# Attention context carried to the output projection by VectorE block transposes and a division there

## The chip, the cores and the metric

One Trainium2 chip, one core. The time is device microseconds of one launch, the median of the runs of one kernel. A core has a matmul array (TensorE, PE in the rows), VectorE (DVE), ScalarE (ACT), GpSimd (POOL) and SyncE (SP), which here only issues transfers. Each engine works through its own list in order, and the lists meet in semaphores.

## What is computed

One transformer layer on x of shape (4, 1024, 256) in float32: normalise, causal attention with 16 heads of width 16, normalise its result and add it to x; then normalise, a gated feed-forward of width 1024 with Hadamard transforms folded into its weights, normalise, add.

```python
q, k, v = ...                                   # (4, 16, 1024, 16) each
scores = einsum('bhqd,bhkd->bhqk', q, k) / 4    # causal
attn = softmax(where(causal, scores, -inf))
ctx = einsum('bhqk,bhkd->bhqd', attn, v)
ctx = ctx.transpose(0, 2, 1, 3).reshape(4, 1024, 256)
o = einsum('bnd,cd->bnc', ctx, W_O) + b_O
x = x + layernorm(o)
x = x + layernorm(ffn(layernorm(x)))
```

## The kernel before

A sequence of 1024 tokens is worked in two halves of 512 tokens, (b, a) with b the sequence and a the half, so there are eight halves. In each half the 16 heads go in four quads of four heads. The steps of a half, with the names that the program gives them:

- "sa" and "row": scores of each query tile on the array, and their row maxima on VectorE, for the whole sequence ahead of its use. A sequence costs VectorE many full-width reads of PSUM here.
- "st" and "exp": the scores again, transposed (keys on partitions), with the maxima folded in; ScalarE takes the exponential into `probs`.
- "pv": `probs` times the values. Each head's value tile is 32 columns wide: 16 values, a column of ones that gives the softmax's denominator, and 15 columns that nobody reads. Four heads stand side by side in the array, so the result of a quad is one PSUM tile of 128x512: head h has partitions 32h to 32h+31, its 16 context rows first, its denominator in row 16; the columns are the 512 tokens. Two PSUM tiles, V0 and V1, take the quads in turn.
- "ctx copy" (L964, ScalarE): the tile to SBUF. This frees V0 or V1.
- "ct" (L1325, array): four 128x128 transposes, tokens onto partitions. "ctx norm" (L1113, L1116, VectorE): reciprocal of the 16 denominators and one multiplication, into the tile `y`.
- after four quads, "cn" (L1333, array): four 128x128 transposes for each pair p of token tiles, features back onto partitions; "cn copy" (L971, ScalarE) into one tile `ctx_nT`; "wo" (L1341, array): four matmuls with W_O. p is 0 and 1.
- "wo add" (L1124), sums, "lna add" (L1142), sums again on VectorE and roots on GpSimd, "x2" on ScalarE, "x2t" (L1348, array): the chain to the feed-forward.
- "gu" (L1361) and "dn" (L1375): the feed-forward's matmuls; "tanh" (L992, ScalarE), "gate" (L1158) and "up" (L1166) on VectorE stand between them.

Six further PSUM tiles, X0 to X5, serve everything but pv. A step on the array takes the next free one and the engine that reads the result gives it back.

The order on every engine is set ahead of the launch by a planner in the program. It has a due time for each step (`WINDOWS`, `AT_ENDS`), an estimated duration (`took`), and what each step has to wait for (`follows`); it fills each engine with the step that is due first among those that could start soon. So steps of two halves and of two sequences are interleaved on the array: while one half's scores run, the other's feed-forward fills in. Some kinds keep their own order (`IN_ORDER`).

W_O is loaded to `wo` with one transfer of 128 partitions, early on, behind the two vectors `scale_dp` and `bo` ("s load", L746 to L748).

## Time and profile before

| | |
|---|---|
| time, median of 3 runs | 952.44 us (952.38 to 952.52) |
| the profiled execution | 951.24 us, its span 949.4 us |
| array (PE) | 97% of the span, 4912 matmul records |
| VectorE | 70% |
| ScalarE | 52% |
| GpSimd | 23% |
| clock of the array | full in every slice but the last |
| transfers | mean 72 GB/s |

The span is cut by the trace at the first and last instruction; the profiled execution is 1.8 us longer than its span, and 1.2 us shorter than the median of the runs. A float32 matmul shows as two records, each of which streams its columns; records overlap their neighbours, so what an array step costs is the distance from its start to the next step's start. A line of the program (L1325) is a step's name in the rows.

### The profile page before, as it was taken

The numbers are of one execution on the slowest core, as the hardware profiler recorded it, in microseconds if no ns is written. First come the engines' busy times: TensorE is split into PE (matmuls) and PEld (weight loads), VectorE is DVE, ScalarE is ACT, GpSimd is POOL, SyncE is SP. The second block draws the span as 40 slices with busy tenths as digits, with TensorE's granted clock in tenths as the row PEclk, the third lists the DMA queues.
The fourth block names the chain that finished last, engine by engine and source line by source line (L and its number), as shares of the span: only waits on it lengthen the run. The fifth ranks groups of instructions, "written<-read, shape, count | busy, mean of one in ns | idle before, by whom it ended". The sixth has DMA issues, their size and how long they took to land.

```text
span 949.4 us, 14382 instructions
## 1 busy us (share of the span) xinstructions
PE 920.1 (97%) x4912; PEld 466.3 (49%) x4912; DVE 662.2 (70%) x1848; ACT 494.0 (52%) x1067; POOL 214.6 (23%) x347
## 2 busy tenths in 40 slices
PE   6999999999999999999999999999999999999996
PEld 3444444435554654446454473445554465334745
DVE  5589896677886777678887686577897675762441
ACT  2355563655555266655664436564664636667321
POOL 3533320120321122222131123021131113111302
PEclk9999999999999999999999999999999999999998
DMA  8990701142210003571120205160220001000000
GB/s 249 296 286 31 226 2 34 35 134 53 62 35 2 1 23 99 175 226 53 46 73 1 68 12 167 48 186 3 62 85 1 1 2 46 1 2 1 12 11 23
DMA packets 72863, 68.17 MB, mean 72 GB/s; under 512 B 9171, under 2 KB 72275, under 8 KB 72787
## 3 DMA queue, kind: packets, MB, share of 16 engines
q1 hardware_dynamic: 72246, 66.72, 23.5%
q8 instruction: 40, 0.66, 0.3%
q10 hardware_dynamic: 544, 0.52, 0.2%
q14 instruction: 33, 0.27, 0.1%
HBM read 37.47 MB, written 29.36 MB: 70 GB/s over the span
## 4 chain that ended last, share of the span: by engine, by line
PE 86%; DVE 6%; ACT 2%; issue 2%; DMA 2%; SPq 1%; POOL 0%; POOLq 0%; DVEq 0%; ACTq 0%
PE psum_X L1361 24%; PE psum_V L1315 13%; PE psum_X L1296 12%; PE psum_X L1268 12%; PE psum_X L1375 12%; DVE row_max L1046 3%; PE psum_X L1341 3%; PE psum_X L1232 3%; PE psum_X L1200 1%; PE psum_X L1325 1%; DMA wug<-w_up_t 1%; ACT probs L955 1%; PE psum_X L1249 1%; PE psum_X L1333 1%; PE psum_X L1210 1%
## 5 line engine op out<-in xcount | busy, mean ns | idle before, releaser
L955 ACT ACTIVATE probs<-psum_X 128x512 f32<-128x512 f32 (+3 forms) x768 | 332.2, 497 | 195.5 <-PE psum_X L1296 188.8
L1361 PE MATMUL psum_X<-late,wug 128*128 128x512 f32 x512 | 255.1, 599 | 1.6 <-ACT late L984 1.4
L1052 DVE CUSTOM_DVE_ANT_0 psum_X<-psum_X,mask 128x128 f32<-128x128 f32 (+3 forms) x384 | 184.0, 504 | 66.4 <-PE psum_X L1268 64.1
L1268 PE MATMUL psum_X<-k_stack,q_stack 96*128 96x512 bf16 (+3 forms) x768 | 216.9, 327 | 3.3 <-DVE row_max L1046 0.9
L1296 PE MATMUL psum_X<-q_stack,k_stack 99*128 99x512 bf16 (+3 forms) x768 | 213.4, 327 | 2.7 <-DVE row_max L1046 0.3
L875 POOL TENSOR_SCALAR_AFFINE_SELECT probs<-probs 128x512 f32<-128x512 f32 x128 | 81.9, 640 | 415.7 <-ACT probs L955 415.6
L1049 DVE TENSOR_REDUCE row_max<-psum_X 128x1 f32<-128x512 f32 x192 | 131.3, 684 | 29.5 <-PE psum_X L1268 29.1
L1315 PE MATMUL psum_V<-probs,v_ones 128*32 128x512 f32 (+3 forms) x1536 | 143.7, 491 | 0.6 <-ACT probs L955 0.2
L1296 PEld LDWEIGHTS psum_X<-q_stack,k_stack 99*128 99x128 bf16 x768 | 71.4, 97 | 116.0 <-issue 49.3
L1375 PE MATMUL psum_X<-wd,hT 128*128 128x256 f32 x512 | 126.1, 380 | 0.9 <-DVE hT L1166 0.9
L1268 PEld LDWEIGHTS psum_X<-k_stack,q_stack 96*128 96x128 bf16 x768 | 71.0, 98 | 111.6 <-issue 65.8
L1361 PEld LDWEIGHTS psum_X<-late,wug 128*128 128x128 f32 x512 | 90.7, 190 | 57.7 <-issue 39.4
L1046 DVE TENSOR_REDUCE row_max<-psum_X 128x1 f32<-128x512 f32 (+3 forms) x152 | 91.3, 652 | 29.2 <-PE psum_X L1274 23.4
L1375 PEld LDWEIGHTS psum_X<-wd,hT 128*128 128x128 f32 x512 | 95.0, 189 | 19.1 <-issue 1.7
L1315 PEld LDWEIGHTS psum_V<-probs,v_ones 128*32 128x32 f32 x1536 | 41.3, 109 | 84.6 <-issue 62.8
L992 ACT ACTIVATE late<-psum_X,scales_ug 128x512 f32<-128x512 f32 x64 | 44.0, 688 | 69.4 <-PE psum_X L1361 69.2
L1158 DVE SCALAR_TENSOR_TENSOR late<-late,psum_X 128x512 f32<-128x512 f32 x64 | 43.6, 682 | 39.7 <-ACT late L992 39.4
L1166 DVE TENSOR_TENSOR hT<-late,psum_X 128x512 f32<-128x512 f32 x64 | 43.9, 686 | 28.8 <-PE psum_X L1361 28.0
L868 POOL TENSOR_TENSOR parts<-rest,parts 128x512 bf16<-128x512 f32 x32 | 37.1, 1158 | 83.7 <-DVE parts L1106 83.6
L1052 DVE DVE_READ_ACCUMULATOR2_ANT row_max<- 128x1 f32 x384 | 53.8, 140 | 0.0
L1341 PE MATMUL psum_X<-wo,late 128*128 128x256 f32 x128 | 30.8, 384 | 0.4 <-ACT late L971 0.2
L997 ACT ACTIVATE ffn_raw<-psum_X 128x512 f32<-128x512 f32 x16 | 9.6, 600 | 41.1 <-PE psum_X L1375 41.1
(96 smaller groups left out, 699.3 us busy)
## 6 DMA issues: line engine op xcount, KB each, us to landing
k_stack<-k_scratch SPq DMA_DIRECT2D x30, 384.0 KB, 4.6
q_stack<-q_scratch SPq DMA_DIRECT2D x24, 384.0 KB, 4.8
q_scratch<-parts SPq DMA_DIRECT2D x16, 384.0 KB, 3.3
k_scratch<-parts SPq DMA_DIRECT2D x16, 384.0 KB, 3.0
xr<-x SPq DMA_DIRECT2D x8, 512.0 KB, 3.8
q_scratch<-parts SPq DMA_DIRECT2D x16, 256.0 KB, 3.5
k_scratch<-parts SPq DMA_DIRECT2D x16, 256.0 KB, 3.1
out<-xr SPq DMA_DIRECT2D x16, 256.0 KB, 2.1
```

Source lines behind the costliest of these rows:

```text
L875: nc.gpsimd.affine_select(out=tile, in_=tile, compare_op=ALU.is_ge, fill=0.0, base=0, pattern=[[0, QUAD], [1, P]], channel_multiplier=-1). ...
L955: nc.scalar.activation(probs[:, slot, h, columns], src[:, columns], ACT.Exp, scale=DH ** -0.5)\
L992: nc.scalar.activation(tanh_g[:, jt % 2], psum[place(*step)[0]][:], ACT.Tanh, scale=scales_ug[:, JT + jt:JT + jt + 1])\
L1046: nc.vector.tensor_reduce(of[:, i % 2, columns], src[:, 0:heads * keys].rearrange("p (h n) -> p h n", h=heads), AX_X, ALU.max).then_inc(ps ...
L1049: nc.vector.tensor_reduce(row_max0[:, i % 2, column:column + 1], src[:, 0:keys], AX_X, ALU.max)\
L1052: nc.vector.tensor_tensor_reduce(src[:, 0:keys], src[:, 0:keys], mask[:, CH - keys:CH], 1.0, MASKED, ALU.add, ALU.max, row_max[:, i % 2, c ...
L1268: last = nc.tensor.matmul(dst[:, keys * i:keys * (i + 1)], q_stack[0:KS, a, head + i, P * qt - CH * a:P * (qt + 1) - CH * a], k_stack[0:KS ...
L1296: nc.tensor.matmul(dst[:, columns], k_stack[0:KM, head, P * kt:P * (kt + 1)], q_stack[0:KM, a, head, columns], start=True, stop=True).then ...
L1315: last = nc.tensor.matmul(psum[bank][32 * h:32 * (h + 1), columns], v_ones[:, kt, col:col + 32], probs[:, slot, h, columns], start=(kt == ...
L1341: last = nc.tensor.matmul(dst[:, D * i:D * (i + 1)], ctx_nT[:, at:at + P], wo[:, c, :], start=(c == 0), stop=(c == DT - 1))
L1361: last = nc.tensor.matmul(psum[bank][:], wug[:, c, j0:j0 + P], x2T[:, c, :], start=(c == 0), stop=(c == DT - 1))
L1375: last = nc.tensor.matmul(psum[bank][:, D * i:D * (i + 1)], hT[:, jt, P * t:P * (t + 1)], wd[:, jt, :], start=(jt == 0), stop=(jt == JT - 1))
```

## The change

- "ctx copy", "ct", "ctx norm", "cn" and "cn copy" are gone. Nothing of the context goes through the array or through ScalarE any more.
- "turn", one per quad, VectorE: a transpose of each 32x32 block of the PSUM tile into `turned` (this gives V0 or V1 back), reciprocal of 16 denominators per partition, and a multiplication. After the block transpose partition 32h+i holds, for head h, token i of each of 16 blocks, with that token's 16 values and its denominator side by side. The even quad of a pair is scaled in place, and the odd quad is scaled into the 16 columns beside it that held what nobody reads.
- "back", one per pair of quads, VectorE: block transpose of the pair's tile into `ctx_nT`. It is now features by tokens, with the features in an order of its own: 32h + 16i + w for value w of head h in quad i of the pair.
- `wo` is loaded in that order: "o load", eight transfers of 16 partitions, after "k first" of the third group, in place of one transfer in "s load".
- "wo" waits for `ctx_ready`, once per half. `attn` holds its sum; it shares memory with `turned`, and `ctx_nT` with `y`. So "turn" of quad 0 waits for "lna add" of the half before, and the first "back" of a half for its "x2t".
- `turn` and `back` keep their own orders in VectorE's list. Some due times and one slack (ScalarE's) are other numbers.

The planner's numbers, as an example: ScalarE's slack and one due time, then the steps.

```diff
-SLACK = {"PE": 58.0, "ACT": 128.0, "DVE": 64.0, "Pool": 205.0, "SP": 1152.0}
+SLACK = {"PE": 58.0, "ACT": 205.0, "DVE": 64.0, "Pool": 205.0, "SP": 1152.0}
-    ("context", 3, 0): (0.003, 0.245), ("ffn", 3, 0): (0.388, 1.461), ("project", 3, 0): (-0.640, -0.510),
+    ("context", 3, 0): (-0.140, 0.102), ("ffn", 3, 0): (0.388, 1.461), ("project", 3, 0): (-0.684, -0.554),
...
-        context = [("ct", b, a, quad) for quad in range(QUADS)]
-        for p in range(TC // 2 + 1):
-            context += [("cn", b, a, p)] if p < TC // 2 else []
-            context += [("wo", b, a, p - 1)] if p else []
-        put("context", b, a, context)
+        put("context", b, a, [("wo", b, a, p) for p in range(TC // 2)])
...
-            needed.append(("ctx copy", b, n // QUADS, n % QUADS) if n >= 0 else ("ctx copy", b - 1, 1, QUADS + n))
+            needed.append(("turn", b, n // QUADS, n % QUADS) if n >= 0 else ("turn", b - 1, 1, QUADS + n))
...
+    if kind == "turn":
+        needed = [("pv", b, a, rest[2], len(PAIRS[a]) - 1)]
+        if rest[2] == 0 and not first:
+            needed.append(("lna add",) + before)
+        return needed + ([("back", b, a, 0)] if rest[2] == 2 else [])
+    if kind == "back":
+        return [("turn", b, a, 2 * rest[2] + 1)] + ([] if first or rest[2] else [("x2t",) + before + (DT - 1,)])
...
-                    sp.dma_start(wo[:], w_o_t.rearrange("(t p) c -> p t c", p=P)).then_inc(scales_loaded, 16)
+                if kind == "o load":
+                    of_head = w_o_t.rearrange("(pair two h w) c -> two h w pair c", two=2, h=QUAD, w=DH)
+                    for h in range(QUAD):
+                        for i in range(2):
+                            at = 32 * h + DH * i
+                            sp.dma_start(wo[at:at + DH], of_head[i, h]).then_inc(wo_loaded, 16)
...
-                if kind == "ctx norm":
+                if kind == "turn":
                     b, a, quad = rest_
-                    heads = src[:].rearrange("p (t h w) -> p t h w", t=TC, h=QUAD)
+                    bank, before = accumulator(b, a, quad)
+                    dve.wait_ge(products, products_of(b, a, quad, KEY_TILES[a][-1]))
                     if quad == 0 and (b, a) != (0, 0):
+                        dve.wait_ge(dve_done, residual_ready)
+                    if quad == 2:
+                        dve.wait_ge(ctx_ready, DT * half(b, a) + 1)
+                    nc.vector.transpose(turned[:, quad % 2], psum[bank][:]).then_inc(psum_taken[bank], 1)
+                    dve.wait_ge(psum_taken[bank], before + 1)
+                    blocks = turned[:, quad % 2].rearrange("p (t w) -> p t w", w=32)
+                    done = step_done(nc.vector.reciprocal(rden[:, quad % 2], blocks[:, :, DH]))
+                    dve.wait_ge(dve_done, done)
+                    both = turned[:, 0].rearrange("p (t i w) -> p t i w", i=2, w=DH)[:, :, quad % 2]
+                    ctx_scaled = step_done(nc.vector.tensor_tensor(both, blocks[:, :, 0:DH],
+                                                                   rden[:, quad % 2].unsqueeze(2).broadcast_to((P, CH // 32, DH)),
+                                                                   ALU.mult))
+                if kind == "back":
+                    b, a, c = rest_
+                    if c == 0 and (b, a) != (0, 0):
                         wait_filled(dve, "x2t", *half_before(b, a), DT - 1)
-                    dve.wait_ge(psum_filled[bank], before + 1)
-                    done = step_done(nc.vector.reciprocal(rden[:], heads[:, :, :, DH]))
-                    dve.wait_ge(dve_done, done)
...
+                    dve.wait_ge(dve_done, ctx_scaled)
+                    nc.vector.transpose(ctx_nT[:, c], turned[:, 0]).then_inc(ctx_ready, 1)
...
-                if kind == "ct":
...
-                if kind == "cn":
...
                 if kind == "wo":
                     b, a, p = rest_
-                    wait_taken(pe, "cn", b, a, p)
+                    if (b, a, p) == (0, 0, 0):
+                        pe.wait_ge(wo_loaded, 16 * 2 * QUAD)
+                    if p == 0:
+                        pe.wait_ge(ctx_ready, DT * (half(b, a) + 1))
```

The order that results, at three places. First the array's list at the end of the last half's attention, before: the last pv, a 128x128 transpose group of ct (L1325), eight of cn (L1333), and the two groups of wo (L1341) with dn between them.

```order
L1315 MATMUL psum_V<-probs,v_ones 32x256 x4
L1315 MATMUL psum_V<-probs,v_ones 32x128 x4
L1361 MATMUL psum_X<-late,wug 128x512
L1325 MATMUL psum_X<-ident,late 128x128 x4
L1361 MATMUL psum_X<-late,wug 128x512 x2
L1333 MATMUL psum_X<-ident,late 128x128 x8
L1361 MATMUL psum_X<-late,wug 128x512
L1341 MATMUL psum_X<-wo,late 128x256 x4
L1375 MATMUL psum_X<-wd,hT 128x256 x2
L1341 MATMUL psum_X<-wo,late 128x256 x4
L1375 MATMUL psum_X<-wd,hT 128x256 x30
L1348 MATMUL psum_X<-ident,late 128x128 x8
```

The same place of the changed kernel (L1309 is pv, L1342 gu, L1322 wo, L1356 dn, L1329 x2t).

```order
L1309 MATMUL psum_V<-probs,v_ones 32x256 x4
L1309 MATMUL psum_V<-probs,v_ones 32x128 x4
L1342 MATMUL psum_X<-late,wug 128x512 x3
L1322 MATMUL psum_X<-wo,late 128x256 x8
L1342 MATMUL psum_X<-late,wug 128x512
L1356 MATMUL psum_X<-wd,hT 128x256 x32
L1329 MATMUL psum_X<-ident,late 128x128 x8
```

The transposes are gone, both groups of wo stand together, and the last gu is behind them, right ahead of dn.

VectorE's list at that place, before: gate and up of the feed-forward, one ctx norm (L1113, L1116), gate and up again, and then the two wo adds with their sums.

```order
L1113 RECIPROCAL rden<-psum_X 128x16
L1116 TENSOR_TENSOR late<-psum_X,rden 128x4x64
L1158 SCALAR_TENSOR_TENSOR late<-late,psum_X 128x512
L1166 TENSOR_TENSOR hT<-late,psum_X 128x512
L1124 TENSOR_TENSOR late<-psum_X,bo 128x512
L1019 BN_STATS stats_lna<-late 128x6 x2
L1124 TENSOR_TENSOR late<-psum_X,bo 128x512
L1019 BN_STATS stats_lna<-late 128x6 x2
L1022 BN_AGGR mv_lna<-stats_lna 128x2 x4
```

The same place of the changed kernel (L1098 to L1104 is turn, L1112 back, L1152 gate, L1160 up, L1118 wo add).

```order
L1098 STREAM_TRANSPOSE late<-psum_V 128x512
L1101 RECIPROCAL rden<-late 128x16
L1104 TENSOR_TENSOR late<-late,rden 128x16x16
L1112 STREAM_TRANSPOSE late<-late 128x512
L1152 SCALAR_TENSOR_TENSOR late<-late,psum_X 128x512
L1118 TENSOR_TENSOR late<-psum_X,bo 128x512
L1002 BN_STATS stats_lna<-late 128x6 x2
L1118 TENSOR_TENSOR late<-psum_X,bo 128x512
L1002 BN_STATS stats_lna<-late 128x6 x2
L1160 TENSOR_TENSOR hT<-late,psum_X 128x512
L1005 BN_AGGR mv_lna<-stats_lna 128x2 x4
```

Two instructions have become four, and the last "up" (L1160), for which dn waits, has moved behind both wo adds.

VectorE's list in the first half's attention, before (L1046 is the row maxima, L1103 and L1106 split a projection into bf16 parts):

```order
L1046 TENSOR_REDUCE row_max<-psum_X 128x1 x11
L1113 RECIPROCAL rden<-psum_X 128x16
L1116 TENSOR_TENSOR late<-psum_X,rden 128x4x64
L1019 BN_STATS stats_ln<-xa 128x6 x4
L1022 BN_AGGR mv_ln<-stats_ln 128x2 x4
L1046 TENSOR_REDUCE row_max<-psum_X 128x1 x5
L1103 TENSOR_TENSOR rest<-psum_X,parts 128x512
```

And of the changed kernel (L1029 is the row maxima, L1043 joins two of them, L1086 splits):

```order
L1029 TENSOR_REDUCE row_max<-psum_X 128x1 x11
L1098 STREAM_TRANSPOSE late<-psum_V 128x512
L1101 RECIPROCAL rden<-late 128x16
L1104 TENSOR_TENSOR late<-late,rden 128x16x16
L1029 TENSOR_REDUCE row_max<-psum_X 128x1 x2
L1002 BN_STATS stats_ln<-xa 128x6 x4
L1005 BN_AGGR mv_ln<-stats_ln 128x2 x4
L1029 TENSOR_REDUCE row_max<-psum_X 128x1 x3
L1098 STREAM_TRANSPOSE late<-psum_V 128x512
L1101 RECIPROCAL rden<-late 128x16
L1104 TENSOR_TENSOR late<-late,rden 128x16x16
L1043 TENSOR_TENSOR row_max<-row_max 128x16
```

A transpose is added at each quad, and the second quad's follows after five maxima: it was held back by ct before.

## Rows read from the trace of the kernel before

**Rows 1.** The page: busy us, share, instructions; the chain by engine; one transfer (us to landing).

```profile
PE 920.1 (97%) x4912; PEld 466.3 (49%) x4912; DVE 662.2 (70%) x1848; ACT 494.0 (52%) x1067; POOL 214.6 (23%) x347
...
PE 86%; DVE 6%; ACT 2%; issue 2%; DMA 2%; SPq 1%; POOL 0%; POOLq 0%; DVEq 0%; ACTq 0%
...
k_stack<-k_scratch SPq DMA_DIRECT2D x30, 384.0 KB, 4.6
```

**Rows 2.** Busy time by stretch: us, then each engine's busy us (instructions).

```profile
75.00:140.00 65.00, 62.30 (x404) 28.91 (x406) 61.28 (x142) 39.03 (x91) 20.87 (x32) 1.00 0.31 94
345.00:450.00 105.00, 105.00 (x553) 50.47 (x554) 79.17 (x233) 62.74 (x129) 23.70 (x34) 1.00 0.41 128
685.00:720.00 35.00, 33.12 (x218) 17.11 (x217) 30.59 (x102) 23.55 (x57) 12.26 (x23) 1.00 0.20 58
```

The columns are PE, PEld, DVE, ACT, POOL, then the array's granted clock, the transfers' share and GB/s.

**Rows 3.** Timeline of the array around two groups of ct: start us, us, step.

```profile
161.34 0.38 PE L1268 MATMUL psum_X<-k_stack,q_stack 96*128 96x512 bf16 x1
161.56 0.22 PE L1274 MATMUL psum_X<-mask,ident 128*128 128x128 bf16 x1
161.71 0.63 PE L1325 MATMUL psum_X<-ident,late 128*128 128x128 f32 x4
162.17 0.60 PE L1296 MATMUL psum_X<-q_stack,k_stack 99*128 99x512 bf16 x2
...
186.65 0.38 PE L1296 MATMUL psum_X<-q_stack,k_stack 99*128 99x512 bf16 x1
186.87 0.61 PE L1325 MATMUL psum_X<-ident,late 128*128 128x128 f32 x4
187.32 1.02 PE L1361 MATMUL psum_X<-late,wug 128*128 128x512 f32 x2
```

**Rows 4.** Groups by line and shape: records, busy us, mean ns, idle before and who ended it.

```profile
L1325 PE MATMUL psum_X<-ident,late 128*128 128x128 f32 x128 | 19.7, 276 | 0.7 <-ACT late L964 0.2 <-DVE row_max L1049 0.2
...
L964 ACT ACTIVATE late<-psum_V 128x512 f32<-128x512 f32 x32 | 19.3, 602 | 22.5 <-PE psum_V L1315 22.4
...
L971 ACT ACTIVATE late<-psum_X 128x512 f32<-128x512 f32 x16 | 9.6, 597 | 24.9 <-PE psum_X L1341 18.2 <-PE psum_X L1333 6.7
...
L1113 DVE RECIPROCAL rden<-psum_X 128x16 f32<-128x16 f32 x32 | 8.1, 255 | 13.9 <-PE psum_X L1325 13.2 <-PE psum_X L1348 0.4
...
L1116 DVE TENSOR_TENSOR late<-psum_X,rden 128x256 f32<-128x256 f32 x32 | 13.6, 424 | 1.1
...
L1103 DVE TENSOR_TENSOR rest<-psum_X,parts 128x512 f32<-128x512 f32 x32 | 21.8, 681 | 5.8 <-ACT parts L933 5.6
...
L1106 DVE CAST parts<-rest 128x512 bf16<-128x512 f32 x32 | 18.1, 564 | 1.1
```

**Rows 5.** Timeline: SyncE's issues after the early loads, and the array step that reads them.

```profile
54.04 3.03 SPq L779 DMA_DIRECT2D k_stack<-k_scratch  x4
...
67.34 0.60 PE L1268 MATMUL psum_X<-k_stack,q_stack 96*128 96x512 bf16 x2
```

**Rows 6.** Timeline from the last half's cn to its x2t.

```profile
877.25 1.04 PE L1333 MATMUL psum_X<-ident,late 128*128 128x128 f32 x8
...
878.12 1.02 PE L1361 MATMUL psum_X<-late,wug 128*128 128x512 f32 x2
...
881.71 1.97 PE L1341 MATMUL psum_X<-wo,late 128*128 128x256 f32 x8
883.51 13.11 PE L1375 MATMUL psum_X<-wd,hT 128*128 128x256 f32 x60
883.71 0.69 DVE L1124 TENSOR_TENSOR late<-psum_X,bo 128x512 f32<-128x512 f32 x1 [1.33 <-PE psum_X L1341]
884.44 0.75 DVE L1019 BATCH_NORM_STATS2 stats_lna<-late 128x6 f32<-128x256 f32 x2
...
892.66 2.07 ACT L977 ACTIVATE late<-xr,shift_lnx,rstd_lnx 128x256 f32<-128x256 f32 x4 [2.31 <-POOL shift_lnx L828]
...
896.46 1.04 PE L1348 MATMUL psum_X<-ident,late 128*128 128x128 f32 x8
```

More of the change, by code:

```diff
@@ L78 @@
     "xt": "PE", "q": "PE", "ckv": "PE", "k": "PE", "v": "PE", "sa": "PE", "mt": "PE", "st": "PE", "pv": "PE",
-    "ct": "PE", "cn": "PE", "wo": "PE", "x2t": "PE", "gu": "PE", "dn": "PE", "wq": "PE", "wug": "PE", "wd": "PE",
-    "xt copy": "ACT", "hi": "ACT", "ckv copy": "ACT", "v copy": "ACT", "exp": "ACT", "ctx copy": "ACT",
-    "cn copy": "ACT", "x2": "ACT", "x2t copy": "ACT", "tanh": "ACT", "dn copy": "ACT", "out norm": "ACT",
+    "wo": "PE", "x2t": "PE", "gu": "PE", "dn": "PE", "wq": "PE", "wug": "PE", "wd": "PE",
+    "xt copy": "ACT", "hi": "ACT", "ckv copy": "ACT", "v copy": "ACT", "exp": "ACT", "x2": "ACT", "x2t copy": "ACT", "tanh": "ACT", "dn copy": "ACT", "out norm": "ACT",
     "wq copy": "ACT", "wug scale": "ACT", "wd scale": "ACT", "minus": "ACT",
     "ln1 sums": "DVE", "ln1 norm": "DVE", "mid": "DVE", "row": "DVE", "join": "DVE", "cut": "DVE",
-    "ctx norm": "DVE", "wo add": "DVE", "lna sums": "DVE", "lna add": "DVE", "lnx sums": "DVE", "gate": "DVE",
+    "turn": "DVE", "back": "DVE", "wo add": "DVE", "lna sums": "DVE", "lna add": "DVE", "lnx sums": "DVE", "gate": "DVE",
     "up": "DVE", "dn sums": "DVE",
@@ L220, in bank_given_back @@
     name = {"xt copy": "xt", "ckv copy": "ckv", "v copy": "v", "row": "sa", "cut": "mt", "exp": "st",
-            "ctx norm": "ct", "cn copy": "cn", "wo add": "wo", "x2t copy": "x2t", "dn copy": "dn",
+            "wo add": "wo", "x2t copy": "x2t", "dn copy": "dn",
             "wq copy": "wq", "wug scale": "wug", "wd scale": "wd"}.get(kind)
@@ L409, in chain_after @@
     if kind == "pv":
-        return [("ctx copy",) + rest[:3]] if rest[3] == len(PAIRS[rest[1]]) - 1 else []
-    if kind == "ct":
-        return [("ctx norm",) + rest]
+        if rest[3] < len(PAIRS[rest[1]]) - 1:
+            return []
+        return [("turn",) + rest[:3]] + ([("back",) + rest[:2] + (rest[2] // 2,)] if rest[2] % 2 else [])
     if kind == "wo":
@@ L424, in chain_after @@
     return [(kind + " scale",) + rest] + ([(kind + " fold",) + rest] if kind == "wd" else [])
-IN_ORDER = ("exp", "row", "hi", "mid", "low", "tanh", "gate", "up", "mask", "ctx norm", "wo add", "max load", "out",
+IN_ORDER = ("exp", "row", "hi", "mid", "low", "tanh", "gate", "up", "mask", "turn", "back", "wo add", "max load", "out",
             "store", "wug scale", "wd fold", "add", "cut", "x2", "dn copy")
@@ L1127, in _ @@
                     for t in (2 * p, 2 * p + 1):
[L1128 removed]
+                        last = moments("lna", TC * a + t, attn[:, t, :])
                     y_summed = step_done(last)
```

105 lines of the change are left out of this document (30 added, 75 removed), and 4 rows, old and new, of tables (ENGINE, kind).

## The prediction, made before the changed kernel ran

> **What bounds the kernel now.** The page comes first: the array is busy 97% of the span, VectorE 70%, ScalarE 52%, and the chain that ends last is 86% array [rows 1]. The array's records have modelled ends and overlap, so 97% alone proves little. Two further views settle it. Busy time by stretch: from 345 to 450 us the array is busy in all of 105.00 us, with VectorE at 79.17 [rows 2]. And the timeline shows the array streaming: 512 bf16 columns take 0.22 us from start to start (161.34 to 161.56), and the steps of two halves follow each other without a gap [rows 3]. So a microsecond of array work that goes is a microsecond of time, as long as the others keep up. The same view of stretches shows where they may not. From 75 to 140 us, where the first half's context is worked among the row maxima, VectorE is busy 61.28 of 65 us and the array 62.30; from 685 to 720 us, the context of half (3, 0), it is 30.59 of 35, and the array has 1.9 us idle [rows 2]. There, and there only, VectorE is the second bound.
>
> **The array's part.** A group of ct starts at 161.71 and its successor at 162.17; the other runs from 186.87 to 187.32 [rows 3]. That is 0.45 us for four transposes, and 32 groups of them make 14.4 us. The eight transposes of cn run from 877.25 to 878.12 [rows 6], 0.87 us, eight times 7.0 us. Together 21.4 us. The record's length (276 ns [rows 4]) isn't the price, because records overlap: 192 of them by length would be 53 us. The Trainium skill (TensorE: Matmul & The Clock Gate, Part 4) gives a transpose on the array about 275 ns in one kernel's context; the length here agrees, the spacing does not, and by its figure the sum would be some 31 us larger, and the time about 905 us.
>
> **Waits ahead of the transposes.** Ahead of 161.71 stands a step of 128 bf16 columns that started at 161.56 and by the spacing above needs 0.06 us: the array stood 0.09 us until the group could go. Ahead of 186.87 nothing is lost (186.65 plus 0.22) [rows 3]. The mean, 0.05 us, for 32 groups of ct and 8 of cn makes 2.0 us; the ends are 0 and 3.8. I take 2.0. The tile switch between pv and the rest stays: 96 stretches of pv in the array's list in both kernels.
>
> **ScalarE** loses 32 copies of 602 ns and 16 of 597 ns, 28.9 us [rows 4]. It is busy 52%, and mostly waits for the array, so I give this nothing.
>
> **VectorE's part.** "turn" has the reciprocal (255 ns) and the multiplication (424 ns) of ctx norm with the same number of elements [rows 4], so only the block transpose of 128x512 from PSUM is new. No row shows one. The nearest that reads a whole PSUM tile takes 681 ns (L1103), and I take that. "back" goes from SBUF to SBUF: between 564 ns (L1106, which writes bf16) and 681 ns, taken as 620 [rows 4]. Below these ends nothing is plausible, since both rows already are plain passes over 512 elements; above, nothing in the trace excludes twice as much (a rival, below). Per half: 4 x 0.68 + 2 x 0.62 = 4.0 us, eight halves 32 us, so VectorE goes from 662 to 694 us, 74% of the new span. Where it lands:
> The four halves with a = 1 are in stretches such as 345 to 450 us, where VectorE has 26 us idle: 4.0 more are hidden. Cost 0.
> The first half: 61.3 + 4.0 = 65.3 us of VectorE's work in a stretch of 65. It can't get shorter although the array's work there drops by 2.9 (21.4 + 2.0, an eighth). The gain of 2.9 is lost and 0.3 more: cost 3.2, between 0 (if the planner pushes row maxima out, as the list's earlier second turn hints) and 4.0.
> The halves (1, 0), (2, 0), (3, 0): 30.6 + 4.0 = 34.6 of 35 us, so at full packing 0.4 of the 2.9 is left: cost up to 2.5 each, at best 0. Before, VectorE at 87% of this stretch came with 1.9 us of array idle, so packing is not free, but rows can move into neighbouring stretches with room. I take 1.0 each, 3.0 in all.
>
> **The end.** In the changed list both wo groups stand together, then one gu, then dn; and the last "up", for which dn waits, stands behind both wo adds on VectorE. Let S be the time at which the array has streamed the second wo. The wo add starts 0.2 later (883.71 against 883.51), with its sums ends at S + 1.7 (0.73 + 0.75), and up (0.69, as any pass over a PSUM tile) at S + 2.4. The array has one gu, 0.86 without the overlap [rows 6]. So it idles about 1.5 us; the ends are 0 and 2.3. The chain to x2t is late by up's 0.7 at most: before, x2 ended at 894.73 and x2t ran at 896.46 [rows 6], 1.7 spare, and now the idle time and three more dn steps are ahead of x2t too. Cost 0. Between the last pv and the first wo stand three gu, 2.6 us, against turn and back, 1.36 + 0.62 and some 0.3 for their waits: hidden, just. If VectorE starts turn a gate late, 0.4 is paid.
>
> **SyncE's part.** Eight issues in place of one, put between the maxima's first loads and the stores of the second half's keys. Four issues there take 3.03 us [rows 5], so eight take 6.1 us, and all that follows is late by up to that: the stores and the loads of q_stack and k_stack. The last load is issued by 57.07, lands 4.6 us later [rows 1], and the array first reads at 67.34: 5.7 us of slack. Cost 0, at worst 0.4. The first wo, for which W_O is needed, is some 70 us on.
>
> **The new waits.** turn stands at the head of VectorE's list until its last pv is done; row maxima, gates and ups queue behind it, and the array waits for the X tiles that these give back. V0 or V1 used to be freed by ScalarE within 0.6 us of pv; but the quad after next is the first to need it, a whole quad of scores later. In the sum: 0, since the planner puts turn where pv is due to be over; its upper end is a rival. turn of quad 0 waits for lna add of the half before, which is in VectorE's own list ahead of it.
>
> **Sum.** -21.4 - 2.0 + 3.2 + 3.0 + 1.5 = -15.7 us. The profiled execution would go from 951.24 to 935.5 (span 949.4 to 933.7); against the median of the runs, 952.44, it is 936.7 us.
>
> **Rivals.**
> 1. All of VectorE's work is hidden: the list's order was worked out anew with it in place. -23.4 plus 0 to 1.5 for the end: 929 to 930.5. For it: VectorE still has a quarter of the span idle. Against: the two dense stretches.
> 2. turn holds up VectorE's list. If each of 32 turns makes the array idle 0.3 us, 9.6 us are given back: 946.3. For it: the two dense stretches have no slack for a wait at the head. Against: four or five X tiles stand between. It would cancel the whole gain only at 0.5 us a turn.
> 3. The block transpose costs twice a plain pass, 1.3 us. VectorE then has 4.0 us more again in each half: the first stretch has 69.3 us of work for 65 (cost 7.2), the three others 38.6 for 35 (cost 2.9 + 3.6 each, 19.5), the end 0.6 more (2.1): -23.4 + 28.8 = +5.4, 957.8 us, slower. The gain is gone from about 1.25 us a transpose on. No row shows the operation, so no row excludes it; what speaks against it is that every plain pass over 512 elements is within 564 to 681 ns. The Trainium skill is of two minds: VectorE: DVE Perf Modes (The three transpose paths) has 311 ns for 128x128, four of which are 1.24 us and this rival; Vector Engine (DVE) Microarchitecture Reference (section 3.8) says it sustains one element per cycle per lane, which is a plain pass. No run here shows it yet.
> 4. The array's work is not what ends last, and the freed spacing fills with waits for ScalarE and VectorE: about 950. The 105.00 of 105 us speaks against.
>
> **How the numbers follow.** Forecast 0.53 (932 to 942), rival 1 0.20, rival 2 0.17, rival 3 0.05, rival 4 0.03, anything else 0.02. The range takes in rival 1 and most of rival 2: 928.5 to 945.5, which leaves out rival 3, rival 4 and the upper end of 2. 0.2% is 1.9 us, about what a measurement of this kernel can tell from no change. Faster by more: forecast, rival 1, rival 2 but for its far end, half of 4, 0.90. Within: 0.03. Slower: rival 3 and the far end of 2, 0.07.
>
> **What would show it.** Array busy about 899 us; no 128x128 transposes but those of xt, x2t and mt. The transpose from PSUM at 0.65 to 0.70 us a record, VectorE near 694 us, ScalarE near 465. In the first 140 us VectorE at 95% or more, and the array with more idle time than the 2.7 us of before. At the end an idle of 1.5 us ahead of dn, released by up. The prediction is wrong if the transposes take over 1 us, if the waits for turn's successors exceed 5 us in all, or if the dense stretches show no added idle time.

## The result, and the profile after

| | before | changed |
|---|---|---|
| median | 952.41 us (951.66 to 953.82, 8 runs) | 947.94 us (943.72 to 949.66, 8 runs) |
| ratio | | 0.9941, 95% interval 0.9926 to 0.9956 |
| the profiled execution, its span | 951.24, 949.4 | 944.07, 942.3 |

Faster by 0.6%, 4.5 us, where 15.7 were forecast. The changed kernel also spreads more: its executions had mean clocks of the array from 0.986 (949.66 us) to 0.995 (944.07, the profiled one), while the kernel before stays at 0.995 to 0.998.

The page of the changed kernel answers to [rows 1]. Busy us, share and instructions first, then the chain by engine:

```profile
PE 905.6 (96%) x4720; PEld 445.4 (47%) x4720; DVE 691.2 (73%) x1896; ACT 465.9 (49%) x1019; POOL 215.2 (23%) x347
...
PE 80%; DVE 11%; ACT 3%; issue 3%; DMA 1%; SPq 1%; POOL 1%; POOLq 0%; DVEq 0%; ACTq 0%
```

192 array records fewer, 29.0 us of VectorE more, 28.1 of ScalarE fewer. But VectorE's share of the chain has gone from 6% to 11%. The new operations, by line and shape (records, busy us, mean ns, idle before), against [rows 4]:

```profile
L1098 DVE STREAM_TRANSPOSE late<-psum_V 128x512 f32<-128x512 f32 x32 | 22.8, 711 | 3.6 <-PE psum_V L1309 3.1
...
L1104 DVE TENSOR_TENSOR late<-late,rden 128x256 f32<-128x256 f32 x32 | 14.3, 448 | 1.1
...
L1112 DVE STREAM_TRANSPOSE late<-late 128x512 f32<-128x512 f32 x16 | 11.3, 706 | 0.2
```

The same three stretches as [rows 2], then two thin places, each with the stretch behind it (us, busy us of PE, PEld, DVE, ACT, POOL; granted clock, transfers):

```profile
75.00:140.00 65.00, 61.19 (x387) 25.99 (x386) 60.21 (x137) 36.85 (x91) 21.28 (x33) 1.00 0.31 97
345.00:450.00 105.00, 104.74 (x546) 49.22 (x545) 82.38 (x242) 59.72 (x125) 23.96 (x34) 1.00 0.41 128
685.00:720.00 35.00, 31.94 (x210) 16.22 (x204) 29.25 (x89) 19.12 (x50) 12.61 (x23) 0.95 0.20 58
484.00:489.00 5.00, 3.24 (x22) 1.59 (x16) 4.50 (x16) 3.73 (x10) 2.84 (x6) 0.98 0.00 1
489.00:492.00 3.00, 3.00 (x4) 0.91 (x4) 0.00 (x0) 1.70 (x4) 0.76 (x2) 0.50 0.51 174
705.00:710.00 5.00, 2.89 (x20) 1.22 (x22) 4.90 (x16) 3.94 (x11) 3.58 (x7) 1.00 0.00 0
711.00:714.00 3.00, 3.00 (x16) 2.33 (x13) 1.70 (x8) 1.08 (x4) 0.63 (x1) 0.50 0.03 5
```

Two things are new. From 484 to 489 and from 705 to 710 us the array is busy some 3 of 5 us. And behind each stands a stretch at a clock of 0.50, 1.2 GHz in place of 2.4, which the kernel before has only in its last slice. What that costs is in one step, ckv of sequence 3 (the projection ahead of its keys and values), four float32 records of 512 columns, here and then in the kernel before:

```profile
488.66 3.63 PE L1226 MATMUL psum_X<-xT,wdkv 128*128 128x512 f32 x4 [0.78 <-ACT xT L925]
```

```profile
490.45 1.98 PE L1232 MATMUL psum_X<-xT,wdkv 128*128 128x512 f32 x4 [0.39 <-DVE row_max L1052]
```

The second place in the timeline, array, VectorE, ScalarE and GpSimd together (start us, us; idle time before in brackets):

```profile
701.96 5.77 ACT L953 ACTIVATE probs<-psum_X 128x128 f32<-128x128 f32 x16 [2.14 <-PE psum_X L1290]
...
702.48 2.04 DVE L1136 SCALAR_TENSOR_TENSOR xr<-late,rstd_lna,xr 128x256 f32<-128x256 f32 x4
...
704.78 0.39 PE L1262 MATMUL psum_X<-k_stack,q_stack 96*128 96x512 bf16 x1
...
704.92 1.40 DVE L1002 BATCH_NORM_STATS2 stats_lnx<-xr 128x6 f32<-128x256 f32 x4
705.01 2.73 PE L1290 MATMUL psum_X<-q_stack,k_stack 99*128 99x384 bf16 x11
...
706.81 0.23 POOL L815 TENSOR_SCALAR var_eps_lnx<-mv_lnx 128x4 f32<-128x4 f32 x1 [1.16 <-DVE mv_lnx L1005]
707.13 1.04 POOL L818 TENSOR_TENSOR rstd_lnx<-var_eps_lnx,minus_half 128x4 f32<-128x4 f32 x1
...
708.67 1.41 POOL L873 TENSOR_SCALAR_AFFINE_SELECT probs<-probs 128x512 f32<-128x512 f32 x2
...
709.46 2.08 PE L1309 MATMUL psum_V<-probs,v_ones 128*32 128x512 f32 x16 [1.72 <-POOL probs L873]
709.51 0.60 DVE L1043 TENSOR_TENSOR row_max<-row_max 128x16 f32<-128x16 f32 x1
```

Eleven scores (L1290) stand in a row in the array's list, each waiting for ScalarE (L953) to free a tile. Then pv (L1309) waits for a mask (L873) that stands behind lnx root (L815, L818) in GpSimd's list, and lnx root waits for VectorE's sums (L1002). The same stage in the kernel before, VectorE's lines and then the array's:

```profile
705.58 0.16 DVE L1060 TENSOR_TENSOR row_max<-row_max 128x16 f32<-128x16 f32 x1
...
707.56 2.12 DVE L1142 SCALAR_TENSOR_TENSOR xr<-late,rstd_lna,xr 128x256 f32<-128x256 f32 x4
...
709.80 1.40 DVE L1019 BATCH_NORM_STATS2 stats_lnx<-xr 128x6 f32<-128x256 f32 x4
```

```profile
707.96 0.34 PE L1268 MATMUL psum_X<-k_stack,q_stack 96*128 96x128 bf16 x2
...
711.05 0.34 PE L1268 MATMUL psum_X<-k_stack,q_stack 96*128 96x384 bf16 x1
...
712.11 0.45 PE L1268 MATMUL psum_X<-k_stack,q_stack 96*128 96x512 bf16 x2
```

Here the array's list has scores for the row maxima of the next quad (L1268) among the others. That quad is open because VectorE has finished the one ahead of it by lna add (L1142): join, which puts two sets of maxima together (L1060), and cut, which splits the result into bf16 parts. In the changed list, with turn and back in between, join (L1043) and cut stand behind lnx sums (L1002), and so the array has nothing but scores for ScalarE while the residual chain runs. This is read from the lists and the timeline; no run moves join and cut alone. The other thin place, at the end of half (1, 1), is alike: ten such scores, and behind them two waits, 0.44 us for VectorE ahead of xt (transposes of x) and 0.78 us for ScalarE ahead of ckv.

**Where the time went.** For each pair of neighbouring array records I took the distance of their starts, less the columns that the first streams (2.4 a ns for bf16, 1.2 for float32, a quarter of the time for pv's 32-column tiles). That splits the profiled execution in streaming and idle time. Streaming: 858.2 us before, 837.8 after, -20.4. Idle: 75.9 before, 89.2 after, +13.3, of which 3.4 is the slow clock (two stretches of 3.4 us, at half speed). Sum -7.1, and the spans differ by 7.1. By stretch the idle time grew:

| us | what | idle before | after | my sum's cost |
|---|---|---|---|---|
| 0 to 67 | head | 7.1 | 7.8 | 0 |
| 67 to 140 | half (0, 0) | 13.7 | 14.6 | 3.2 |
| 140 to 267 | half (0, 1) | 9.1 | 12.5 | 0 |
| 347 to 496 | half (1, 1) | 10.4 | 14.3, 1.7 of it clock | 0 |
| 575 to 716 | half (2, 1) | 13.1 | 15.0, 1.7 of it clock | 0 |
| 267 to 347, 496 to 575, 716 to 794 | halves (1, 0), (2, 0), (3, 0) | 11.7 | 12.7 | 3.0 |
| 794 to 896 | half (3, 1), end | 8.1 | 10.7 | 1.5 |
| from 896 | last feed-forward | 2.6 | 1.5 | 0 |

The stretches are the same times in both kernels, though the changed one is 7 us ahead by the end. Cut at each kernel's own x2t instead, the growth of the halves (0, 1), (1, 1) and (2, 1) is 3.5, 3.4 and 1.0, that of (1, 0), (2, 0) and (3, 0) together 2.1, and that of half (3, 1) 1.9.

### The profile page after: what moved, and what is told of

It reads as the page before. It is cut to its first block, busy times and chain, and to the rows that moved or that the text cites. A ratio compares the mean times of both kernels' runs of the same rounds, so it can differ in the third digit from the quotient of the medians.

```text
span 942.3 us, 13919 instructions
## 1 busy us (share of the span) xinstructions
PE 905.6 (96%) x4720; PEld 445.4 (47%) x4720; DVE 691.2 (73%) x1896; ACT 465.9 (49%) x1019; POOL 215.2 (23%) x347
## 4 chain that ended last, share of the span: by engine, by line
PE 80%; DVE 11%; ACT 3%; issue 3%; DMA 1%; SPq 1%; POOL 1%; POOLq 0%; DVEq 0%; ACTq 0%
PE psum_X L1342 22%; PE psum_V L1309 13%; PE psum_X L1356 11%; PE psum_X L1262 11%; PE psum_X L1290 10%; DVE row_max L1029 4%; PE psum_X L1226 3%; PE psum_X L1322 3%; ACT probs L953 2%; PE psum_X L1194 1%; DMA wug<-w_up_t 1%; PE psum_X L1204 1%; PE psum_X L1329 1%; DVE xr L1136 1%; DVE psum_X L1035 1%
## 5 line engine op out<-in xcount | busy, mean ns | idle before, releaser
L953 ACT ACTIVATE probs<-psum_X 128x512 f32<-128x512 f32 (+3 forms) x768 | 328.9, 498 | 224.4 <-PE psum_X L1290 214.6
L1342 PE MATMUL psum_X<-late,wug 128*128 128x512 f32 x512 | 257.2, 601 | 1.7 <-ACT late L967 1.1
L1290 PE MATMUL psum_X<-q_stack,k_stack 99*128 99x512 bf16 (+3 forms) x768 | 212.2, 327 | 5.0 <-ACT probs L953 0.9
L873 POOL TENSOR_SCALAR_AFFINE_SELECT probs<-probs 128x512 f32<-128x512 f32 x128 | 82.7, 648 | 416.6 <-ACT probs L953 416.4
L1309 PE MATMUL psum_V<-probs,v_ones 128*32 128x512 f32 (+3 forms) x1536 | 144.1, 492 | 2.5 <-POOL probs L873 1.7
L1032 DVE TENSOR_REDUCE row_max<-psum_X 128x1 f32<-128x512 f32 x192 | 131.3, 684 | 20.2 <-PE psum_X L1262 19.4
L1290 PEld LDWEIGHTS psum_X<-q_stack,k_stack 99*128 99x128 bf16 x768 | 71.4, 97 | 123.4 <-issue 48.6
L1356 PE MATMUL psum_X<-wd,hT 128*128 128x256 f32 x512 | 125.9, 381 | 2.3 <-DVE hT L1160 2.3
L1342 PEld LDWEIGHTS psum_X<-late,wug 128*128 128x128 f32 x512 | 89.9, 190 | 59.2 <-issue 38.9
L1029 DVE TENSOR_REDUCE row_max<-psum_X 128x1 f32<-128x512 f32 (+3 forms) x152 | 91.0, 651 | 24.6 <-PE psum_X L1268 20.3
L1356 PEld LDWEIGHTS psum_X<-wd,hT 128*128 128x128 f32 x512 | 94.6, 190 | 21.1 <-issue 4.1
L1309 PEld LDWEIGHTS psum_V<-probs,v_ones 128*32 128x32 f32 x1536 | 41.8, 109 | 83.8 <-issue 63.3
L1152 DVE SCALAR_TENSOR_TENSOR late<-late,psum_X 128x512 f32<-128x512 f32 x64 | 43.7, 682 | 36.3 <-ACT late L975 36.1
L1160 DVE TENSOR_TENSOR hT<-late,psum_X 128x512 f32<-128x512 f32 x64 | 43.7, 683 | 27.7 <-PE psum_X L1342 27.2
L931 ACT ACTIVATE parts<-psum_X 128x512 bf16<-128x512 f32 x32 | 18.6, 598 | 30.7 <-PE psum_X L1226 26.8
```

The costliest lines, as they stand in the source:

```text
L873: nc.gpsimd.affine_select(out=tile, in_=tile, compare_op=ALU.is_ge, fill=0.0, base=0, pattern=[[0, QUAD], [1, P]], channel_multiplier=-1). ...
L953: nc.scalar.activation(probs[:, slot, h, columns], src[:, columns], ACT.Exp, scale=DH ** -0.5)\
L1029: nc.vector.tensor_reduce(of[:, i % 2, columns], src[:, 0:heads * keys].rearrange("p (h n) -> p h n", h=heads), AX_X, ALU.max).then_inc(ps ...
L1032: nc.vector.tensor_reduce(row_max0[:, i % 2, column:column + 1], src[:, 0:keys], AX_X, ALU.max)\
L1152: nc.vector.scalar_tensor_tensor(out=tanh_g[:, jt % 2], in0=tanh_g[:, jt % 2], scalar=1.0, in1=src[:], op0=ALU.add, op1=ALU.mult).then_inc ...
L1290: nc.tensor.matmul(dst[:, columns], k_stack[0:KM, head, P * kt:P * (kt + 1)], q_stack[0:KM, a, head, columns], start=True, stop=True).then ...
```

## Experiments

Theory A, my prediction's: VectorE's added work is what costs. Theory B: the order of the lists, made anew for it, is. Both have the clock on top. The medians below stand beside the kernel before on the same chip (952.5 to 953.8 us); the ratios carry the comparison.

**One side alone, in either order.** In the kernel before, most of the array's transposes go:

```diff
-                    for t in range(TC):
+                    for t in range(1):
                         last = nc.tensor.transpose(dst[:, P * t:P * (t + 1)], ctx_raw[:, i % 2, P * t:P * (t + 1)], ident[:])
...
-                    for i in range(2):
-                        for c in range(DT):
+                    for i in range(1 if (b, a) != (0, 0) else 2):
+                        for c in range(1 if (b, a) != (0, 0) else DT):
```

> The kernel before with 138 of its 192 transposes of the context left out on the array (one of four in each ct; one of four in each cn, but for the first half), so its output is not the reference's; VectorE and ScalarE do all that they did, on other data. It prices the array's part of the change alone. If the array is what ends last and the spacing of 0.113 us is the price, 138 x 0.113 = 15.6 us go: 936.8 us. If the freed time fills with waits for VectorE or ScalarE (the other theory: VectorE was already the second bound before anything was added), no more than half of it comes: 944 us or more.

Measured 943.49 us, ratio 0.989 (0.9874 to 0.9907): 10.3 of 15.6 us. That is between the two expectations. A third is lost with nothing added anywhere; idle time rises from 75.9 to 82.3 us.

In the changed kernel VectorE's transposes shrink:

```diff
-                    nc.vector.transpose(turned[:, quad % 2], psum[bank][:]).then_inc(psum_taken[bank], 1)
+                    nc.vector.transpose(turned[:, quad % 2, 0:width], psum[bank][:, 0:width]).then_inc(psum_taken[bank], 1)
...
-                    nc.vector.transpose(ctx_nT[:, c], turned[:, 0]).then_inc(ctx_ready, 1)
+                    nc.vector.transpose(ctx_nT[:, c, 0:width], turned[:, 0, 0:width]).then_inc(ctx_ready, 1)
```

> The changed kernel with VectorE's block transposes cut from 512 to 32 columns in all halves but the first (28 from PSUM, 14 from SBUF), so its output is not the reference's; order, waits and all other work stay. VectorE is rid of about 42 x 0.64 = 27 us. Theory A: VectorE's added work is what ate the gain, in the stretches between the second wo and x2t of each half with a = 1, and the idle array there brought the clock falls: then the time drops by 7 to 12 us, to 936 to 941, and the granted clock is as before the change (0.995 or more). Theory B: VectorE's load is hidden, and the new order of the array's list (both wo together, nothing left to fill the time until x2t) is what costs: then it stays within 2 us of the changed kernel, 946 to 950.

Measured 943.90 us, 0.9892 (0.9874 to 0.9909), between the two theories. But its profiled execution has the idle time of the changed kernel, 89.2 us, in the same places. Up to 5.1 us of it is slow clock (10.2 us at half speed), 3.4 in the changed kernel, so the other waits are 84.1 against 85.8 us. The first thin place of this kernel, where the changed kernel has the same step at 484.86:

```profile
484.59 1.93 PE L1292 MATMUL psum_X<-q_stack,k_stack 99*128 99x256 bf16 x8 [0.29 <-DVE row_max L1032]
486.96 0.66 PE L1215 MATMUL psum_X<-ident,xa 128*128 128x128 f32 x4 [0.44 <-DVE row_max L1035]
488.40 1.19 PE L1228 MATMUL psum_X<-xT,wdkv 128*128 128x512 f32 x1 [0.78 <-ACT xT L925]
```

The same rows with the same idle times. VectorE has 19.4 us less to do (691.2 to 671.8 below), not the 27 expected, because the short transposes still take 0.21 us each:

```profile
PE 906.1 (96%) x4720; PEld 445.5 (47%) x4720; DVE 671.8 (71%) x1896; ACT 466.0 (49%) x1019; POOL 214.9 (23%) x347
```

So theory A fails for this order, but for some 1.7 us: what the array waits for is hardly the transposes' time. Its executions are at 0.992 to 0.996, the changed kernel's at 0.986 to 0.995, and most of the better median goes with that. Why lighter transposes spare clock falls is open.

The array's transposes back in the changed kernel:

```diff
+                    for extra in range(12):
+                        at = P * (extra % TC)
+                        nc.tensor.transpose(dst[:, at:at + P], ctx_nT[:, 0, at:at + P], ident[:])
```

> The changed kernel with 24 needless array transposes a half put back ahead of the wo groups (12 each, into the tile that wo then overwrites), 192 in all, so that the array has its old count of work and VectorE keeps its new work. If the array ends last everywhere: 192 x 0.113 = 21.7 us more, 969.6. If VectorE sets the pace in stretches around wo, part of these lie in idle time, and busy stretches may spare a clock fall: 958 to 966.

Measured 967.88 us, 1.0142 (1.0118 to 1.0166): 19.2 us above the changed kernel by the ratios (1.0142 - 0.9941, of 953.8 us). The array's price was right. The new lists with all the old array work are thus 1.4% slower than the kernel before.

VectorE's load alone in the kernel before:

```diff
+                    for extra in range(1 + quad % 2):
+                        at = 2 * quad + extra
+                        dve.wait_ge(dve_done, step_done(nc.vector.tensor_reduce(spare[:, at:at + 1], src[:], AX_X, ALU.max)))
                     done = step_done(nc.vector.reciprocal(rden[:], heads[:, :, :, DH]))
```

> The kernel before with VectorE's new load alone: six needless passes over a PSUM tile of 128x512 a half (a maximum each, 0.69 us, as long as a block transpose) ahead of the reciprocals of ctx norm, 48 in all, 33 us. The array's list and its work stay. If VectorE's load is hidden in this order: 953 to 955. If the load itself is what ate the gain, as my prediction had it in the dense stretches: 957 to 962.

Measured 979.47 us, 1.0273 (1.0256 to 1.0289): 26.5 us for 31.4 us more of VectorE's work (662.2 to 693.6), outside both expectations. The array's waits in it (line, releaser: us in total, times, longest):

```profile
PE psum_X L1337 <- DVE late L1120: 9.5, 8, 1.5
...
PE psum_X L1300 <- DVE late L1120: 2.2, 3, 1.2
PE psum_X L1272 <- DVE late L1120: 2.1, 3, 0.9
```

L1337 is cn, L1120 the multiplication of ctx norm. The passes stand one behind the other between ct and cn and hold one of the X tiles as long, so this run prices the load together with its place in that chain. Its profiled execution also has three slow stretches, worth up to 5.1 us. There, in a list that wasn't made for it, most of the added load is on the path; in the changed kernel's list, 19.4 us of such work came with no more than 1.7 us of waits.

**The planner's numbers.** The diff changes windows, ends and a slack as well. The changed kernel with the old ones, and the kernel before with the new:

```diff
-SLACK = {"PE": 58.0, "ACT": 205.0, "DVE": 64.0, "Pool": 205.0, "SP": 1152.0}
+SLACK = {"PE": 58.0, "ACT": 128.0, "DVE": 64.0, "Pool": 205.0, "SP": 1152.0}
...
```

> The changed kernel with the planner's windows, its numbers for the ends and ScalarE's slack as they were before the change. Its list has the same ten scores in a row ahead of x2t (1, 1), but maxima among them ahead of x2t (2, 1). If the new numbers are what brought the idle stretches and the clock falls, it is faster than the changed kernel, 940 to 944 us, with a clock of 0.995. If the numbers were chosen for the new costs, or matter little, it is at 947 to 953.

> The kernel before with the planner's new windows, numbers for the ends and slack of ScalarE. If these numbers are better whatever the context costs, it is below the kernel before, 947 to 950. If they only suit the changed costs, it is slower, 955 to 985.

Measured 954.36 us, 1.001 (0.9998 to 1.0022), and 989.88 us, 1.0383 (1.0362 to 1.0404), both above what was expected. With the old numbers the change is worth nothing: 6.6 us slower than with the new ones by the ratios, idle time 99.2 us, up to 8.5 of it slow clock. The new ones ruin the kernel before. The numbers are part of the change's price and of its gain.

**The clock.** Needless scores in the two thin places:

```diff
+                    if (b, a, quad) in ((2, 0, 1), (3, 0, 1)) and kt:
+                        nc.tensor.matmul(dst[:], k_stack[0:KM, head, P * kt:P * (kt + 1)], q_stack[0:KM, a, head, :],
+                                         start=True, stop=True)
                     nc.tensor.matmul(dst[:, columns], k_stack[0:KM, head, P * kt:P * (kt + 1)],
```

> The changed kernel with one needless score of 512 columns on the array ahead of each of 12 scores of quad 1 of halves (2, 0) and (3, 0), each into the tile that the real score then overwrites: the two places where the array is thinly used between the second wo and x2t, and where its granted clock fell. That is 2 x 12 x 0.22 = 5.3 us more array work. Theory: the thin stretches bring the falls of the clock. Then falls at these two places go, the clock is 0.995 or more in most executions, and the time drops by some us below that of the changed kernel (to 943 to 946) although the array has more to do. Rival: the falls come from elsewhere or by chance; then the clock stays at 0.986 to 0.995 and the time at 948 to 953.

Measured 942.57 us, 0.9881 (0.9865 to 0.9898), clocks 0.994 to 0.998: 5.1 us more streaming on the array and 5.7 us less time by the ratios. The same places in its profile:

```profile
484.00:489.00 5.00, 5.00 (x39) 2.34 (x39) 4.97 (x12) 4.59 (x14) 2.53 (x6) 1.00 0.00 0
489.00:492.00 3.00, 2.22 (x16) 1.38 (x14) 2.39 (x10) 1.92 (x7) 2.29 (x6) 1.00 0.00 1
706.00:711.00 5.00, 4.27 (x35) 2.23 (x31) 4.90 (x17) 4.02 (x11) 3.25 (x7) 1.00 0.00 0
711.00:714.00 3.00, 3.00 (x29) 1.60 (x21) 1.54 (x6) 2.41 (x9) 1.05 (x2) 1.00 0.00 0
```

Both stretches at 0.50 are gone. This execution had two others, at 23 and 115 us, behind a wait for the first feed-forward weights and in the first half's row maxima, and its span is that of the changed kernel's profile (942.1, 942.3): the gain is in the other executions. The run further down fills these two as well.

**The end.** One swap:

```diff
+        for engine, early, late in (("PE", ("gu", 3, 0, 7, 3), ("wo", 3, 1, 0)), ("DVE", ("up", 3, 0, 7), ("wo add", 3, 1, 0))):
+            ops = self.program[engine]
+            ops.remove(early)
+            ops.insert(ops.index(late), early)
```

> The changed kernel with one swap at the end: the last gu of half (3, 0) goes ahead of the two wo of half (3, 1) on the array, and the last up ahead of the two wo adds on VectorE, in a pause that VectorE has there. If the 1.39 us for which dn waits is on the path to the end, the time drops by about 1.4 us against the changed kernel (in the profile: no such wait, the span 941 at a clock of 0.995). If x2t, behind dn, was late anyway, nothing is gained.

Measured 944.54 us, 0.9915 (0.9902 to 0.9928), 2.5 us below the changed kernel by the ratios, whose intervals just overlap. Its profile at the same clock, 0.995, has a span of 938.6 against 942.3. The wait for hT of 1.4 us is gone; one thin place kept its clock this time (1.7), which with 1.4 makes 3.1 of these 3.7. The direction is shown, the size less well.

> The needless scores of the run before with fillers (2 x 12), the swap of the end, and three more fillers where the array waits: 20 transposes ahead of the first wug, 6 ahead of the maxima's transpose of quad (0, 1, 0), and one score of 512 columns ahead of each of 8 scores of quad (0, 0, 2). If falls of the clock follow thin stretches wherever they are, the clock is 0.997 in nearly every execution and the time 939 to 942, with less spread. If the falls at 23 and 115 us had another cause, they stay, and the time is 941 to 944.

The diff is that of the two runs before together, with the further fillers that the expectation names. Measured 939.25 us, 0.9858 (0.9845 to 0.9871), clocks 0.996 to 0.997 in all executions, within 2 us of each other. With 9.6 us of needless streaming on board it is 7.9 us faster than the changed kernel by the ratios.

**A better order.** A random search over the planner's numbers, for the earliest end by its own costs; the same effort for both kernels:

```diff
-SLACK = {"PE": 58.0, "ACT": 205.0, "DVE": 64.0, "Pool": 205.0, "SP": 1152.0}
+SLACK = {"PE": 26.0, "ACT": 5.0, "DVE": 3.0, "Pool": 58.0, "SP": 1152.0}
...
```

> The changed kernel with other planner numbers (windows, ends, slacks), found by a random search for the earliest end by the planner's own costs (907.5 in place of 919.7 in its arithmetic, where the kernel before has 930.6). If what the change lost lies in the order, part of these 12 us is real: 936 to 943. If the order was as good as VectorE's load allows, it is no better than the changed kernel: 946 or more.

> The kernel before with numbers found by the same search with the same effort (924.4 in place of 930.6 by the planner's costs; the reciprocals' tile has two halves in turn). It tells whether a better order is open to the kernel before as well. If the search finds real time in both: 946 to 950. If it only fits the planner's costs: 952 to 960.

Measured 930.81 us, 0.9768 (0.9756 to 0.9781), for the changed kernel, better than either expectation; 956.14 us, 1.0035 (1.0026 to 1.0045), for the kernel before. So the change can be worth 21.7 us, and the search alone doesn't bring it: the kernel before gets nothing from it. One search each doesn't exclude a better order for the kernel before. Page and waits of the array of the faster one:

```profile
PE 897.7 (97%) x4720; PEld 445.5 (48%) x4720; DVE 686.9 (74%) x1896; ACT 468.0 (50%) x1019; POOL 216.4 (23%) x347
...
L1112 DVE STREAM_TRANSPOSE late<-psum_V 128x512 f32<-128x512 f32 x32 | 22.8, 712 | 13.1 <-PE psum_V L1323 12.9
...
PE psum_X L1370 <- DVE hT L1174: 1.9, 2, 0.9
```

The transposes take as long as ever, VectorE is as full as in the changed kernel, and the array's idle time is 76.2 us, as in the kernel before (75.9). Two controls in this order, with the edits of the runs above:

> The changed kernel with the searched numbers and 24 needless array transposes a half put back ahead of the wo groups, 192 in all. If the searched order gains because the array's transposes are gone and nothing else ends last, 192 x 0.106 to 0.113 = 20 to 22 us come back: 950.5 to 953, the kernel before. If the searched order is good by itself (it has idle stretches to hide them in), only part comes back: below 947.

> The changed kernel with the searched numbers and VectorE's block transposes cut from 512 to 32 columns in all halves but the first, so its output is not the reference's. VectorE is rid of 27 us. If its load is hidden in this order: within 1.5 us of 930.8. If some of it is still on the path, as 23.4 us less of the array's work would suggest with 21.7 gained: 926 to 929.

Measured 951.78 us, 0.9984 (0.9973 to 0.9995): the array's transposes cost 20.6 us here by the ratios, all but 1.5 us of the gain. And 930.10 us, 0.9758 (0.9741 to 0.9774), with 18.1 us less on VectorE (686.9 to 668.8):

```profile
PE 896.4 (97%) x4720; PEld 445.0 (48%) x4720; DVE 668.8 (72%) x1896; ACT 468.1 (50%) x1019; POOL 216.2 (23%) x347
```

That much of VectorE's transposes costs nothing that can be measured here: it is hidden.

> The changed kernel with the searched numbers, the two wo of the last half ahead of the first dn on the array (which waits 0.94 us for the last up there), and one needless score of 512 columns ahead of each of 8 scores of quad 1 of half (3, 0), where the clock fell at 701 us. If both readings hold: 0.9 us for the wait, 1 to 1.7 for the clock, 928 to 929.5 with a clock of 0.997. If not: 930 to 932.5.

```diff
+        ops = self.program["PE"]
+        ops.remove(("dn", 3, 0, 0, 0))
+        ops.insert(ops.index(("wo", 3, 1, 1)) + 1, ("dn", 3, 0, 0, 0))
...
+                    if (b, a, quad) == (3, 0, 1) and kt > 1:
```

Measured 929.90 us, 0.9763 (0.9747 to 0.9779), clock 0.997 throughout. It lies between its two expectations. It's 0.9 us below e10 in the medians and not told apart from it by the ratios. Of the kernels that compute the layer it's the fastest here, with e10 beside it.

## Why the prediction was wrong

**Right.** The array's price: 21.4 us forecast, 20.4 by streamed columns, 20.6 and 19.2 when put back. The block transpose: 0.68 forecast, 0.711; the other, 0.62, 0.706; VectorE's total 694, 691.2; ScalarE near 465, 465.9. Rival 3, the doubled transpose, is dead at 711 ns. The Trainium skill has one element per cycle per lane (Vector Engine (DVE) Microarchitecture Reference, section 3.8), and the trace agrees: the transpose is within 4% of a plain pass, 681 ns. Four times the 311 ns that the Trainium skill gives for 128x128 in bf16 (VectorE: DVE Perf Modes, The three transpose paths) is not what it takes. This rival's break-even, put at 1.25 us a transpose, is about 1.1 by the prediction's own terms. SyncE's o load cost 0, as forecast: its eight issues took 3.84 us, and from 30 to 67 us the array's idle time is 1.8 us in both kernels. The 0.7 us by which the head grew lie ahead of them, in the wait for the first feed-forward weights (1.8 us before, 2.7 after, 1.9 in e7 and 2.4 in e8). Off: the array's busy time, put at 899 us, is 905.6.

**Right, the end.** 1.5 us of idle time ahead of dn, released by the last up:

```profile
869.58 3.62 PE L1322 MATMUL psum_X<-wo,late 128*128 128x256 f32 x16
...
873.03 1.02 PE L1342 MATMUL psum_X<-late,wug 128*128 128x512 f32 x2
873.23 0.69 DVE L1118 TENSOR_TENSOR late<-psum_X,bo 128x512 f32<-128x512 f32 x1 [0.25 <-PE psum_X L1322]
873.95 0.75 DVE L1002 BATCH_NORM_STATS2 stats_lna<-late 128x6 f32<-128x256 f32 x2
874.62 0.67 DVE L1160 TENSOR_TENSOR hT<-late,psum_X 128x512 f32<-128x512 f32 x1
...
875.44 3.91 PE L1356 MATMUL psum_X<-wd,hT 128*128 128x256 f32 x17 [1.39 <-DVE hT L1160]
```

The wo add starts 0.2 after the stream's end, up ends at S + 2.26 where I had S + 2.4, and the array stands 1.39 us.

**The step that failed first: "The four halves with a = 1 are in stretches such as 345 to 450 us, where VectorE has 26 us idle: 4.0 more are hidden. Cost 0."** Three of them cost 3.4 + 3.9 + 1.9 us, 3.4 of it clock. I had read VectorE's room from a stretch in the middle of such a half. Their context is worked at their end, and there the kernel before already had little room. My sum made no use of this row, at whose end the first x2t of half (1, 1) stands, at 496.44:

```profile
475.00:500.00 25.00, 23.13 (x146) 12.76 (x147) 21.85 (x78) 16.47 (x41) 9.67 (x18) 1.00 0.22 68
```

But too little room on VectorE isn't what cost there, since e2 has the same waits with lighter transposes. In halves (1, 1) and (2, 1) it is the thin places of the section on the result. In half (0, 1) the growth lies in no single place, and its cause is open.

Worse, I took 685 to 720 us for the context of half (3, 0). By the x2t at 715.87 in the kernel before it is the end of half (2, 1) and the first quads of (3, 0). The dense stretches were the right worry in the wrong halves: the halves (1, 0), (2, 0), (3, 0), charged 3.0, cost 1.0, or 2.1 if cut at x2t.

**Second: the cost put on VectorE's load.** The first half was charged 3.2 because 65.3 us of work don't fit in 65. VectorE did 60.2 us in that stretch (93%, where the prediction asked for 95% or more), as the planner moved rows out, and the array's idle time grew by 0.9. I named the planner as a reason for a lower end and didn't take it. In a list planned with the load in it the load costs little or nothing, as e2 and e13 show. What costs, by the timeline of the thin places, is how little is left for the array while a chain runs. Without the clock, idle time grew 9.9 us where the sum had 5.7.

**Third: the clock.** The sum had none. Two stretches at half speed cost 3.4 us in the profiled execution, and more in others: the median is 3.9 us above it. That the profiled execution (forecast 935.5, measured 944.07) missed by 8.6 us is made up by 1.0 (columns), 4.2 (idle) and 3.4 (clock).

**The rivals.** Rival 1, all hidden, 929 to 930.5, was given 0.20, and is what the change does in e10 and e13, in another order. Rival 2 named a time near the result (946.3), by another way: lighter turns (e2) took away at most 1.7 us of waits. The nearest was rival 4, freed spacing that fills with waits, given 0.03 on the strength of 105.00 busy us in 105: e1 shows a third of the forecast gain going into waits at once.

## What to carry to other kernels

Ahead of taking work off the engine that ends last, look in the order for what remains for it while each chain of other engines runs, there where the removed step stood; work removed there can leave a hole, and an average over a calm stretch doesn't show it. When a list is planned, plan it again for each variant, and for the old kernel with the same effort: here the same edit is worth nothing, 0.6% or 2.3% by the planner's numbers alone. And read the clock of every execution beside its time: a spread that follows the clock is a cost that no single profile holds.
